# Row maxima on 64 array rows: each half of the columns on its own half of the array's rows

### Which function is being tuned?

```python
def _L0_cond_ref(x, mask, Wq, Wo):          # x (16, 512, 1024), NH = 8, dk = 64
    xt = jnp.transpose(x, (0, 2, 1))
    q = xt @ Wq.T
    qh = q.reshape(B, T, NH, dk).transpose(0, 2, 1, 3)
    scores = scale * jnp.einsum('bhqd,bhkd->bhqk', qh, qh)
    cmask = mask[:, None, None, :]
    rmask = mask[:, None, :, None]
    logits = (scores * cmask + (1.0 - cmask) * NEG) * rmask
    attn = jax.nn.softmax(logits, axis=-1)
    ctx = jnp.einsum('bhqk,bhkd->bhqd', attn, qh)
    ctx = ctx.transpose(0, 2, 1, 3).reshape(B, T, D)
    out = ctx @ Wo.T
    return jnp.transpose(out, (0, 2, 1))
...
    x = x + _L0_cond_ref(x, cond_2048, L0_cond_Wq, L0_cond_Wo)
    x = x + _L1_cond_ref(x, cond_2048[:, None, :], L1_cond_b)   # depthwise causal conv, 1024 taps
```

### What does the change do?

The matmul for each half of the columns took all 128 rows of the array: `keys` (`hi` above `lo`) against `quer` (`mhi` twice). Now the first half of the columns takes rows 0 to 63 and the second half rows 64 to 127, and both operands come from `quer`: `mhi` against `mhi`. The two matmuls still write the two halves of one slot of `misc`, which are two banks. The count of matmuls, their 512 columns, the waits and the signals are as before; the maxima are now those of the product of the masked high parts.

```diff
                 k = 2 * (nxt[1] % 2) + nxt[2]
                 for h in range(2):
-                    last = pe.matmul(out[:, half(h)], keys[:, k, tok(q)], quer[:, k, half(h)], start=True, stop=True)
+                    rows = slice(DK * h, DK * h + DK)
+                    last = pe.matmul(out[:, half(h)], quer[rows, k, tok(q)], quer[rows, k, half(h)], start=True, stop=True)
                 last.then_inc(full, 1)
```

### What does the profiler show before the change?

How to read it: one execution, slowest core, us unless ns; L and a number is a source line. 1 busy time by engine, 2 the same in 40 slices (tenths; PEclk the granted TensorE clock), 3 DMA queues, 4 the chain that set the end, 5 groups by cost and what they waited for, 6 DMA issues and landing times. The chain is left out here.

```text
span 4288.0 us, 56952 instructions
## 1 busy us (share of the span) xinstructions
PE 4140.9 (97%) x18688; PEld 2978.4 (69%) x18688; DVE 2495.8 (58%) x2260; ACT 2849.5 (66%) x3905; POOL 2602.8 (61%) x1044
## 2 busy tenths in 40 slices
PE   7999999999999999999999999999999999999799
PEld 4776767677676767767676776767677676767598
DVE  4664555556455655645565565556556565655676
ACT  4775767667576766757676675767667576766465
POOL 4775757667576766757676675757667575766300
PEclk8999999999999999999999999999999999999999
DMA  3323333232333323233333323333332333332488
GB/s 103 82 67 71 80 83 94 69 89 65 72 80 81 94 71 87 65 74 80 79 94 73 85 65 76 79 77 94 75 84 67 77 79 75 94 74 60 128 283 269
DMA packets 286191, 385.34 MB, mean 90 GB/s; under 512 B 148947, under 2 KB 217171, under 8 KB 285782
## 3 DMA queue, kind: packets, MB, share of 16 engines
q1 hardware_dynamic: 285910, 381.57, 34.9%
HBM read 112.28 MB, written 67.11 MB: 42 GB/s over the span
## 5 line engine op out<-in xcount | busy, mean ns | idle before, releaser
L698 POOL TENSOR_TENSOR plo<-p,phi 128x1024 fp32r<-128x1024 f32 x1024 | 2597.5, 2548 | 1405.1 <-ACT phi L628 1390.2
L742 DVE TENSOR_REDUCE mrow<-misc 128x1 f32<-128x1024 f32 x1024 | 1215.0, 1218 | 1076.9 <-PE misc L470 1073.2
L626 ACT ACTIVATE p<-sc 128x512 f32<-128x512 f32 x2048 | 1109.9, 594 | 848.7 <-PE sc L509 622.6
L522 PE MATMUL pv<-phi,val 128*128 128x512 f32 x4096 | 1136.1, 399 | 42.2 <-issue 42.2
L628 ACT ACTIVATE phi<-p 128x1024 fp32r<-128x1024 f32 x1024 | 1086.6, 1061 | 32.5
L522 PEld LDWEIGHTS pv<-phi,val 128*128 128x128 f32 x4096 | 766.5, 188 | 252.1 <-issue 76.6
L508 PE MATMUL sc<-quer,keys 128*128 128x512 f32 x2048 | 916.8, 448 | 22.9 <-issue 17.5
L509 PE MATMUL sc<-quer,keys 96*128 96x512 f32 x2048 | 810.1, 396 | 0.0
L526 PE MATMUL pv<-plo,val 128*128 128x512 f32 x2048 | 648.3, 397 | 0.7 <-POOL plo L698 0.7
L470 PE MATMUL misc<-quer,keys 128*128 128x512 f32 x2048 | 599.9, 401 | 23.4 <-DMA keys<-lo 11.7
L508 PEld LDWEIGHTS sc<-quer,keys 128*128 128x128 f32 x2048 | 386.3, 189 | 199.9 <-issue 75.0
(11 more groups left out here) (67 smaller groups left out, 2646.8 us busy)
## 6 DMA issues: line engine op xcount, KB each, us to landing
keys<-hi SPq DMA_DIRECT2D x256, 256.0 KB, 3.1
quer<-mhi SPq DMA_DIRECT2D x256, 256.0 KB, 4.4
keys<-lo SPq DMA_DIRECT2D x128, 256.0 KB, 4.9
quer<-mlo SPq DMA_DIRECT2D x128, 256.0 KB, 3.8
xo<-x SPq DMA_DIRECT2D x64, 512.0 KB, 3.9
x<-xo SPq DMA_DIRECT2D x64, 512.0 KB, 5.0
xin<-x SPq DMA_DIRECT2D x16, 2048.0 KB, 13.4
out<-stage SPq DMA_DIRECT2D x64, 512.0 KB, 6.4
```

Source lines behind the costliest of these rows:

```text
L522: pe.matmul(pv[:, half(h)], val[:, i, t, part, :], phi[:, t % NPHI, half(h)], start=(t == 0 and part == 0), stop=False)
L626: act.activation(p32[:, t % NP32, half(h)], sc[:, h, :], ACT.Exp, scale=SCALE).then_inc(s_p32, 1)
L698: pool.tensor_tensor(plo[:, t % NPLO, :], p32[:, t % NP32, :], phi[:, t % NPHI, :].bitcast(F32), ALU.subtract).then_inc(s_plo, 1)
L742: reduced = dve.tensor_reduce(mrow[:, q:q + 1], misc[:, k, :], AX.X, ALU.max)
```

### How long did it take before?

| | before |
|---|---|
| device time, median of 3 | 4297.24 us |
| span of the profiled execution | 4288.0 us |
| PE busy | 4140.9 us (97%), 18688 matmuls |
| PE weight loads busy | 2978.4 us (69%) |
| ScalarE busy | 2849.5 us (66%) |
| GpSimd busy | 2602.8 us (61%) |
| VectorE busy | 2495.8 us (58%) |
| granted TensorE clock, tenths of full speed | 8 in the first of 40 slices, then 9 |
| matmuls of the maxima (L470) | 2048, busy 599.9 us, mean 401 ns |

### What was expected?

TensorE was taken to bound the attention: 235 us from overlapping pairs, less 45 us for changes of rows, leaves 190 us; less 45 us given back to GpSimd and ScalarE, 4297 - 145 is about 4152 us, range 4060 to 4285.

### Did it help?

Change in run time: -0.28%.

| | before | changed |
|---|---|---|
| device time, median of 9 runs each | 4294.95 us (4292.55 to 4297.84) | 4284.52 us (4281.2 to 4285.69) |
| ratio, 95% interval | | 0.9972 (0.9963 to 0.9982) |
| span of the profiled execution | 4288.0 us | 4279.9 us |

The account below looks back on a forecast made before the run.

Parts of the forecast that it names:

- the price of a change of rows: Five groups a head, 640 times: full rows to half rows and back costs 0.07 us at most, 45 us in all.
- second value: At each of 1280 switches: waiting out a matmul's pipeline, 0.40 - 0.23 = 0.17 us, 218 us in all.
- its side cases: Maxima with 0.17 us for each switch: 4515 us if pairs do not overlap, about 4280 us if they do; slower 0.13.
- TensorE bounded the attention: Attention: TensorE busy 1955.5 of 2000 us; what its stream loses comes off the end if other engines keep up.
- The overlap: A block's two maxima matmuls stream side by side, 0.23 us instead of 0.46; 1024 blocks give 235 us.
- A side case of the prediction: Maxima pairs overlap but each switch waits 0.17 us: 235 and 218 us nearly cancel, about 4280 us.
- The term for other engines: Heads without projections: GpSimd, 2.54 us a step, and ScalarE take over; a quarter of the gain, 45 us, given back.

### Why was the prediction right in its direction and wrong in its size?

**The main cause of the 10.4 us.** Two large terms nearly cancel. Each head has eight blocks (128 rows of scores, two matmuls each) in five groups that stand between matmuls on full rows, 1024 blocks and 640 groups in all. The two matmuls of a block do run side by side, which is worth 224 us: with both halves of the columns on the same half of the rows, and all else as changed, the kernel took 4508.5 us against 4284.5 us. Going from full rows to half rows and back costs 212 us: the same run against the 4296.2 us of the kernel before beside it. That these two differences add up to the gain is no check of them, since both use the same run. The starts of the matmuls in the traces are one: 0.227 us saved for each of 1024 blocks is 232 us, and 0.38 to 0.39 us paid for each of 640 groups is 244 us, of which part fell into waits.

**The step that failed: the price of a change of rows.** The forecast of 4152 us set 0.07 us for the way from full to half rows and back, 45 us for 640 groups. It took that from the gap around a transpose with 8 output partitions, as the nearest case in the profile. The way there and back costs 0.38 to 0.39 us, and 212 us in all, about five times as much. By the trace the row it read had no such change in it: behind eight ordinary 128x128 transposes the gap is nearly the same. In the changed kernel the score matmuls behind the narrow transpose and behind the ordinary ones stand like this:

```profile
2005.93 0.27 PE L484 MATMUL misc<-ident_r,mrow 128*8 128x128 f32 x1
2005.96 0.48 PE L509 MATMUL sc<-quer,keys 128*128 128x512 f32 x1
2006.28 0.40 PE L510 MATMUL sc<-quer,keys 96*128 96x512 f32 x1
...
2008.39 0.80 PE L478 MATMUL misc<-ident_r,keys 128*128 128x128 f32 x8
2009.03 0.47 PE L509 MATMUL sc<-quer,keys 128*128 128x512 f32 x1
2009.33 0.40 PE L510 MATMUL sc<-quer,keys 96*128 96x512 f32 x1
```

0.32 us from L509 to L510 behind the narrow one and 0.30 us behind the ordinary ones, where 0.23 is usual. So most of the 0.07 us stands behind ordinary transposes as well. The matmuls with 96 rows next to those with 128 show nothing either, 0.23 us each way. No row of before had a matmul on half the rows, so the price could not be read there. The prediction had a second value, 0.17 us a change (a matmul's 0.40 us less the 0.23 us at which the next one follows), which it kept for its side cases; it is close to the 0.19 us measured (0.38 / 2). That is in part luck: it stood for waiting out the matmul before, and the change is made up otherwise.

**What a change consists of.** The first half is before the new kind of matmul: it starts 0.32 us instead of 0.23 us after the last one of the old kind. The second is its weights: between matmuls of one kind the next weights load under the running matmul, but across a change the load starts with the matmul (both at 2001.45 us in the changed kernel's trace), and the second pair, or the second full matmul, follows at 0.33 us instead of 0.23. The Trainium skill, TensorEngine Tiling (Array Packing), Key Properties, says that changing the tiling mode drains the TensorE. The traces agree that a change costs time, 0.10 us before and 0.10 us behind each. Whether the array is empty at that point they do not show: the first half-row matmul starts at 2001.45 us, 0.07 us before the recorded end of the last full one (2001.12 + 0.40), and the ends of matmuls are modelled. Setting eight groups a head instead of five, with the same matmuls, was 106 us slower than its control with full rows (4366.2 against 4259.9 us), where five groups are 10 us faster than theirs. That shows the number of changes to be what the time hangs on.

**What held.** TensorE bounded the attention. The overlap was forecast at 235 us and measured at 224 us; in the trace the two of a pair start 0.004 us apart and the pair takes the time of one. The Trainium skill, TensorE: Matmul & The Clock Gate, Measured speedup vs the span model, has about 4 ns of issue for each further tile, and the trace agrees. A side case of the prediction, pairs that overlap and 0.17 us for every change of rows, gave about 4280 us, and the kernel took 4284.5 us. It was given too little weight, and the 4152 us too much.

**The term for other engines** was a give-back of 45 us, for stretches where GpSimd and ScalarE would take over. It had the wrong sign for what came. With hardly any time taken from TensorE there was nothing to give back; instead, part of the new cost fell into waits that were there already. A head has eight steps; in the first head of most pairs the two with one block became 0.33 us longer together, and a later one without maxima, where TensorE had waited for GpSimd, 0.25 us shorter. In the second heads the first of the two lasts 3.8 to 3.9 us with or without the change, in three of four. By the distances alone the changed kernel would have been 12 us slower; by its steps it is 9.4 us faster.

**The operands** are not a cause: full rows with both operands from one tensor took 4295.7 us, 1.0003 (0.9993 to 1.0013) of the kernel before.

**What stays open.** With four groups a head of two blocks each, half rows took 4434.1 us and full rows 4453.2 us, a gain of 19 us, where the distances say 40 us and five groups give 10 us. Both of those kernels were slowed by over 140 us: TensorE waited for VectorE's late reductions, and the granted clock fell to its lower level behind such waits. So the pair is weak. Whether a kernel with fewer changes of rows and VectorE's order kept would gain what the distances say was not run.

### What carries over to other kernels?

Two matmuls that each use half of the array's rows and write different banks cost what one costs, but only inside a run of such matmuls: here every run paid 0.38 us for its two changes, so it needs at least two pairs to pay (a pair gives 0.22 to 0.23 us). Before splitting matmuls over the rows, count the runs and not the matmuls, and set them next to each other where the order of the other engines allows it: fewer and longer runs were over 140 us slower here, because VectorE's work moved. When a price is taken from a neighbouring row, look for a row without the suspected cause: if it shows the same gap, the row says nothing.

### What did the runs show that was not expected?

The control with full rows, which only sets the second block of a step behind the context matmuls, was 34 us faster than the kernel before: 4259.93 us, 0.9918 (0.9902 to 0.9935). By its trace the second step of most first heads is 0.36 us shorter and the third of most second heads 0.44 to 0.45 us, the kind that lasted 3.8 to 3.9 us whatever its maxima took. Why was not tested.

VectorE's `lo`, one SBUF tile less another, took 1.22 us where it started 0.03 us ahead of GpSimd's subtraction, and 3.43 us where it started 1.1 us behind it; VectorE's reductions out of PSUM took 1.22 us on average in both kernels. With the maxima regrouped so that one more reduction of 1.2 us stood ahead of it, the kernel with full rows was 157 us slower (4453.2 against 4296.2 us), part of it at the lower granted clock.
